# A two-layer graph attention kernel: context two steps behind the scores instead of three

### What is the reference?

```python
for k in range(L):                      # L = 2; B, N, E, FF = 8, 1024, 256, 128
    q = jnp.einsum('bnd,fd->bnf', x, Wq[k]) + bq[k]
    kk = jnp.einsum('bnd,fd->bnf', x, Wk[k]) + bk[k]
    scores = jnp.einsum('bof,bif->boi', q, kk) / SCALE
    scores = jnp.where(mask, -10000000000.0, scores)
    attn = jax.nn.softmax(scores, axis=2)
    attn = jnp.where(mask, 0.0, attn)
    ctx = jnp.einsum('boi,bid->bod', attn, x)
    ctx = jnp.einsum('bnd,ed->bne', ctx, Wc[k])
    x = layer_norm(x + ctx, ln_g[k], ln_b[k])
```

### What was edited?

`LAG` goes from 3 to 2. The weights of two tiles (`weight`) are made ahead of the residual row `y` in VectorE's step, as `y` now reads a pair of weights in the very step that makes them. `WIDE`, the number of projection groups that use four PSUM banks (two of which the contexts use later), ends one step earlier.

```diff
-    WIDE = FIRST_GROUPS + sum(map(len, FIRST_SCHEDULE[:3]))
+    WIDE = FIRST_GROUPS + sum(map(len, FIRST_SCHEDULE[:2]))
...
-    LAG = 3
+    LAG = 2
...
+                if exists(p, last, v) and v % 2 == 1:
+
+                    two = slice((v - 1) % RING, (v - 1) % RING + 2)
+                    dve.wait_ge(inverted, p * STEPS + v + 1)
+                    nc.vector.tensor_tensor(weight[:, two], inverse[:, two], has_edge[:, two],
+                                            ALU.mult).then_inc(weighted, 1)
                 if exists(p, last, u):
 
                     r = u % RING
...
                                                    scalar=weight[:, r:r + 1],
                                                    in1=nodes[node_set(p, u // TILES)][:, u % TILES, :],
                                                    op0=ALU.mult, op1=ALU.add).then_inc(y_made, 1)
-                if exists(p, last, v) and v % 2 == 1:
-
-                    two = slice((v - 1) % RING, (v - 1) % RING + 2)
-                    dve.wait_ge(inverted, p * STEPS + v + 1)
-                    nc.vector.tensor_tensor(weight[:, two], inverse[:, two], has_edge[:, two],
-                                            ALU.mult).then_inc(weighted, 1)
```

### What did one profiled run look like?

The page is one execution under the profiler, slowest core; times in us unless marked ns, Lnnn a source line. Parts: engine busy times, 40 slices in busy tenths (PEclk is TensorE's granted clock), DMA queues, the critical chain, the costliest instruction groups (busy, mean ns, idle before and its releaser), DMA issues.

```text
span 695.3 us, 14755 instructions
## 1 busy us (share of the span) xinstructions
PE 684.4 (98%) x5101; PEld 502.3 (72%) x5101; DVE 626.6 (90%) x1295; ACT 512.9 (74%) x840; POOL 489.8 (70%) x809
## 2 busy tenths in 40 slices
PE   8899999999999999999999999999999999999996
PEld 6577767777776777767777776777767777776765
DVE  6899989999998998999999998899989989888897
ACT  6877897767777788776777778877686777777661
POOL 4997766677667676677667667667767667667686
PEclk9999999999999999999999999999999999999999
DMA  9886899899999999789999798898999985586474
GB/s 334 293 190 157 180 238 193 183 181 208 220 200 216 194 189 241 159 198 214 209 219 215 185 196 211 190 208 182 210 213 177 249 176 121 116 147 127 108 151 122
DMA packets 351298, 134.15 MB, mean 193 GB/s; under 512 B 325492, under 2 KB 342904, under 8 KB 351224
## 3 DMA queue, kind: packets, MB, share of 16 engines
q1 hardware_dynamic: 350768, 132.41, 86.5%
q0 software_dynamic: 160, 0.52, 0.2%
q10 hardware_dynamic: 296, 0.26, 0.1%
HBM read 43.52 MB, written 8.39 MB: 75 GB/s over the span
## 4 chain that ended last, share of the span: by engine, by line
PE 95%; DVE 2%; issue 1%; DMA 1%; ACT 1%; POOL 0%; POOLq 0%; DVEq 0%; ACTq 0%
PE proj_ps L1121 23%; PE ctx_ps L1256 16%; PE ctx_ps L1257 16%; PE ctx_ps L1258 16%; PE scores_ps L1227 8%; PE scores_ps L1221 8%; PE scores_ps L1222 8%; PE ctx_ps L1121 1%; DMA landing<-halves 1%; DVE halves L1003 1%; PE scores_ps L1273 0%; PE proj_ps L1162 0%; DVE masked_scores L994 0%; ACT probs_ps L767 0%; DVE y L1030 0%
## 5 line engine op out<-in xcount | busy, mean ns | idle before, releaser
L1256 PE MATMUL ctx_ps<-z,landing 128*128 128x256 f16 x1024 | 279.1, 273 | 1.0 <-DVE y L1030 0.6
L1257 PE MATMUL ctx_ps<-z,landing 128*128 128x256 f16 x1024 | 279.1, 273 | 0.0
L1258 PE MATMUL ctx_ps<-z,landing 128*128 128x256 f16 x1024 | 279.1, 273 | 0.0
L994 DVE CUSTOM_DVE_ANT_0 masked_scores<-scores_ps,penalty 128x1024 f32<-128x1024 f32 x128 | 156.0, 1218 | 30.3 <-PE scores_ps L1227 28.8
L767 ACT ACTIVATE probs_ps<-masked_scores,exp_bias,minus_scale 128x1024 f32<-128x1024 f32 x124 | 149.8, 1208 | 4.2
L1003 DVE SCALAR_TENSOR_TENSOR halves<-probs_ps,halves 128x1024 f16<-128x1024 f32 x124 | 151.1, 1219 | 0.0
L646 POOL TENSOR_TENSOR var_eps<-moments,eps 128x1 f32<-128x1 f32 x124 | 28.1, 227 | 150.1 <-DVE moments L1052 150.1
L787 ACT ACTIVATE halves<-probs_ps 128x1024 f16<-128x1024 f32 x124 | 125.7, 1014 | 2.2
L1256 PEld LDWEIGHTS ctx_ps<-z,landing 128*128 128x128 f16 x1024 | 100.2, 98 | 19.7 <-DVE y L1030 0.9
L1257 PEld LDWEIGHTS ctx_ps<-z,landing 128*128 128x128 f16 x1024 | 100.2, 98 | 18.0
L1258 PEld LDWEIGHTS ctx_ps<-z,landing 128*128 128x128 f16 x1024 | 100.2, 98 | 11.6
(11 more groups left out here) (150 smaller groups left out, 1047.8 us busy)
## 6 DMA issues: line engine op xcount, KB each, us to landing
adj_in<-in_adj SPq DMA_DIRECT2D x56, 512.0 KB, 4.7
nodes<-in_x SPq DMA_DIRECT2D x32, 256.0 KB, 3.5
out<-nodes SPq DMA_DIRECT2D x31, 256.0 KB, 2.9
nodes<-in_adj SPq DMA_DIRECT2D x8, 512.0 KB, 6.8
landing<-halves SPq DMA_TRANSPOSE x127, 3.8
xT<-x_halves SPq DMA_TRANSPOSE x56, 3.9
landing<-in_L_gnn_Wc SPq DMA_DIRECT2D x2, 256.0 KB, 5.0
gain<-in_L_gnn_ln_g POOLq DMA_DIRECT2D x1, 256.0 KB, 6.4
```

Source lines behind the costliest of these rows:

```text
L994: nc.vector.tensor_tensor_reduce(out=masked_scores[:, :], in0=scores_ps[:, :], in1=penalty[s % 2][:, t, :], scale=-1.0 / SCALE, scalar=3e3 ...
L1256: nc.tensor.matmul(ps, high, zz[:, i, 0, :], start=i == 0, stop=False)
L1257: nc.tensor.matmul(ps, high, zz[:, i, 1, :], start=False, stop=False)
L1258: done = nc.tensor.matmul(ps, low, zz[:, i, 0, :], start=False, stop=i == TILES - 1)
```

### What were the times without the change?

| | |
|---|---|
| time, median of 3 runs | 697.3 us |
| profiled execution, own time | 697.29 us |
| profiled execution, span | 695.3 us |
| TensorE matmuls | 684.4 us busy, 98% of the span |
| VectorE | 626.6 us, 90% |
| ScalarE | 512.9 us, 74% |
| GpSimd | 489.8 us, 70% |
| chain that ended last, TensorE's share | 95% |
| granted TensorE clock, mean | 0.998 |
| TensorE busy in 0 to 40 us | 35.19 us |
| TensorE busy in 40 to 650 us | 610 us of 610 |
| TensorE busy in 650 to 695 us | 39.26 us of 45 |

### Faster or slower?

Slower: a run takes 8.2% more time than it did.

The change makes the kernel slower. Its median is 753.9 us (749.0 to 759.8 in 3 runs) against 697.3 us before; the ratio is 1.0817, with a 95% interval of 1.0783 to 1.0851. The profiled execution has a span of 751.9 us, 56.6 us over the 695.3 us of before. One of the three executions of the kernel before took 1470 us and is left out of the ratio; thirteen later ones took 696.8 to 698.0 us.

A forecast was written before the change was run, and what follows sets the result against it. The prediction took TensorE to bound the kernel, busy 98% of the span. From 697.3 us it added 11 (steady part), 5 (last steps) and 1 (start) and took off 1 (drain): 713 us, range 700 to 735.

The forecast's parts named there:

- The steady part: Steps with projection groups: the transpose lands 0.35 us late at two steps; 0.1 us on each of some 115 steps, 11 us.
- The rival to be beaten: Stalls shift VectorE ahead until transposes land just in time, short tail, shorter drain: 696 us; within 2% had chance 0.43.
- The tail: Last steps, without projection groups: 4.78 us each, 0.86 more than before, over some 6 steps 5 us lost.
- the drain: After the last scores: last context starts one step earlier but waits for the final split; at most 2 us back, 1 counted.
- The start: First steps: fewer wide banks cost about 1 us; the reordered weight costs VectorE nothing new.

### Why was the prediction wrong?

**The main cause.** Three steps from scores to context left each tile's chain of mask, exponential, split and transposing DMA 4.3 us to spare in the mean, and 1.4 us at the least; two steps leave none. If TensorE never waits, it comes to a tile's context 13.01 us after the tile's scores start; over 112 tiles of the changed kernel the shortest chain took 13.03 us. So a landing (the time from a transpose's issue until its data has arrived) above some 3.7 us now stops TensorE, unless it has just stopped for the tile before: the context of one tile whose transpose took 5.90 us began 2.76 us late, and TensorE waited 42 us for landings in all. The proof is in three runs. With the distance put back to three, all else kept, the two-step kernel's 753.9 us became 698.5 us (697.2 before). With VectorE's split cut to 16 columns, which shortens the chain by 1.1 us a tile and leaves TensorE's work and the transfers as they are, the two-step kernel took 724.7 instead of 753.9 us, while the same cut in the three-step kernel gave only 696.0 against 697.2.

**Direction and path: right.** The prediction said that TensorE bounds the kernel, that no matmul is taken away, and that the transposes would come on TensorE's path. TensorE's share of the chain of waits fell from 95% to 53%.

**The steady part, where the prediction failed: 11 us forecast, 43.7 measured.** This term alone carried the time out of the range of 700 to 735 us. It was 0.1 us for each of 115 steps; the 112 steps between the start and the tail lost 0.39 us each. Two things were wrong in it.

First, the lateness was read from one tile and a median landing, which gave 0.35 us. The means over steps 8 to 124 of the same trace of before say something else: the mask 1.82 us after the start of the scores, 7.57 from there to the end of the split, 0.07 to the issue, a landing of 4.32 (its median is 3.8, its longest 6.9), 0.14 of handing over. That is 13.92 us, against the 10.42 + 2.59 = 13.01 at which TensorE is due: 0.91 us late. The tile that was read is a fair one up to the issue (9.58 us after its scores, 9.46 in the mean); the miss is the median landing and the handing over, which was left out. 50 of the 127 landings took over 4 us, and a median does not show them.

Second, the prediction lowered the price of a late tile to below a third, on the ground that VectorE catches up. A stall helps one tile only. It gives the next tile, whose mask has begun already, that much to spare; the split of the tile after it comes behind the stall, and that tile is late in full again. Worked out by this rule from each tile's own recorded times, the 112 steps of the changed kernel take 625.7 us; recorded are 628.8. An even lateness of 0.91 us would cost every second step, 0.91 / 2 = 0.45 us a step. That this lies near the 0.39 measured is in part luck. The loss is uneven: 29 of the 112 steps hold 39.9 of the 45.3 us by which all exceed 5.21. And the same rule with every tile's times from the trace of before gives 68 us in place of 43.7, mainly because the landings of the changed kernel were shorter, 4.06 us in the mean of the same steps against 4.32. No run shows why.

**The rival to be beaten.** The strongest other side was that the stalls would shift VectorE ahead until each transpose just lands in time, and the time would be 696 us. That was the same error taken to its end: the steady part lost 43.7 us. Lighter side work for VectorE and ScalarE did not help either; with it the two-step kernel took 752.3 us.

**The tail: 5 us lost forecast, 5.3 measured; the drain: 1 us gained forecast, 1.8 lost.** The loss in the last seven steps was sized well. The shorter drain did not come: from the last scores to the end the kernel took 20.49 us, 18.65 before. The forecast had named a reason against it, that the last context waits for the final tile's split, and yet counted 1 us back. With the distance put back to three and the other two edits kept, this end took 19.65 us in the profiled execution, so some 1.0 of the 1.8 us does not come from the distance.

**The start: 1 us forecast, 5.7 measured in the profiled execution.** The missing slack is paid there too. Part of it, 1.7 us at most, is a stretch of 3.4 us at 1.2 GHz at 43.8 us. With short adjacency loads for later pairs, an execution without that stretch was 2.1 us later at step 8 than before. The earlier end of the wide banks and the reordered weight cost 1.3 us together (698.5 us against 697.2 with the distance put back); the forecast had 1 us for the banks and nothing for the weight, and no run parts the two.

**What stays open.** Why so many transposes land late is settled only in part. Short adjacency loads gave back 14.6 us, small copies for the node transposes another 4.3, and light node loads, stores and side work on top of that 5.4. But 19 of 127 transposes still took 4 to 5.5 us with little else on the queue, and one order of the queue was as good as the other. The trace of that last run has a lead: a packet of the two DMA queues that the profile marks as instruction was under way during each of these 19, and the 71 transposes without such a packet took 3.78 us at most. In the changed kernel 26 of the 35 landings over 4 us are of this kind, and 21 of its 29 slow steps, with 32.2 of their 39.9 us, waited for such a tile. No run took these packets away, so the cause stays open.

### What carries over to other kernels?

Before a software pipeline is shortened by a step, add up the whole chain that the step was hiding, over many tiles and with the mean and the tail of its DMA's landing time; compare the sum with the time that the busy engine leaves. When what is left is near zero, the engine at the limit pays for late transfers, and a stall returns only part: the tile behind it has that much to spare, the next one has not. If the distance must be short, shorten the chain first.

### What did the runs show of the hardware?

Transposes of the same size, all issued from one queue, landed between 3.6 and 6.9 us after issue in the kernel before. With the other transfers of later pairs cut to 4 to 16 KB each (the last pair's stores apart) they still took 3.6 to 5.5 us. There the 71 transposes during which no packet of the queues marked as instruction moved landed within 3.78 us, and all 19 that took over 4 us had one under way; such packets are 74 in the whole run, 0.94 MB. A load cut from 512 to 8 KB went from 4.5 us to 2.3, not to near nothing. TensorE's clock fell to 1.2 GHz for 3.4 us at a time in three places of the changed kernel, with waits of 2.05, 2.56 and 2.76 us in front; waits of 2.97 us (ending at 346.2) and 2.60 us (ending at 370.0) were not followed by it. And the kernel with short adjacency loads, whose profiled execution has no such stretch before its last 4 us, was still 42 us slower than before in its span (737.3 against 695.3).
